# A graph-attention kernel: the one-hot of the targets made on ScalarE in two passes instead of on VectorE in one

### Which function is being tuned?

```python
h = jnp.maximum(_layernorm(x, axis=-1), 0.0)
z = h @ W.T
z_src = z[src]
z_dst = z[dst]
logits = z_src @ a_src + z_dst @ a_dst + e_feat @ a_e
e = jax.nn.leaky_relu(logits, ALPHA)
m = jax.ops.segment_max(e, dst, num_segments=N)
ex = jnp.exp(e - m[dst])
denom = jax.ops.segment_sum(ex, dst, num_segments=N)
alpha = ex / denom[dst]
h_out = jax.ops.segment_sum(alpha[:, None] * z_src, dst, num_segments=N)
return x + h_out
```

### What was edited?

VectorE compared each broadcast target with the window's node numbers (`is_equal`). Now ScalarE makes the absolute difference |node - dst| (`Abs` with scale -1 and the node number as bias) in a bf16 buffer `apart`, and from it relu(1 - apart), which is 1 where the two are equal and 0 elsewhere. The first pass stands in ScalarE's order after `agg`, the second after `aggT`. VectorE keeps the window's node numbers for it in `id_now`. The release of the input buffers (`prepared`) waits for the first pass.

```diff
         is_dst = sb("is_dst", [WN, GE + (LEFT + RIGHT) * CH], BF16)
+        apart = sb("apart", [WN, GE + (LEFT + RIGHT) * CH], BF16)
+        one_col = sb("one_col", [WN, 1], F32)
         d3_now = sb("d3_now", [WN, 2, 3, 3], BF16)
+        id_now = sb("id_now", [WN, 2, 3], F32)
...
                 def targets(k):
 
                     h = k.c % 2
-                    wait(pe, is_dst_made, k.times(1, 1))
+                    wait(pe, d3_kept, k.times(1, 1))
+                    wait(pe, is_dst_made, k.times(3, 3))
                     wait(pe, d_kept, k.times(1, -1))
...
+                views = ((slice(0, GE), slice(0, GE), 1),
+                         (slice(GE, GE + LEFT * CH), slice(0, LEFT * CH), 0),
+                         (slice(GE + LEFT * CH, None), slice(GE - RIGHT * CH, GE), 2))
+
+                def distances(k):
+
+                    h = k.c % 2
+                    n_loads = 4
+                    if has(k, 0, NW):
+                        act.wait_ge(loaded[h], 16 * n_loads * k.turns(2, 2))
+                    else:
+                        act.wait_ge(loaded[h], 16 * (n_loads * k.turns(2) + 2))
+                    wait(act, is_dst_made, k.times(3))
+                    wait(act, id_kept, k.times(1, 1))
+                    for to, of, w in views:
+                        nc.scalar.activation(apart[:, to], dst_bc[0:WN, h, of], ACT.Abs, scale=-1.0,
+                                             bias=id_now[:, h, w:w + 1]).then_inc(apart_made, 1)
+
+                def one_hots(k):
+
+                    wait(act, d_summed, k.times(1))
+                    act.wait_ge(apart_made, k.times(3, 3))
+                    for to, of, w in views:
+                        nc.scalar.activation(is_dst[:, to], apart[:, to], ACT.Relu, scale=-1.0,
+                                             bias=one_col[:]).then_inc(is_dst_made, 1)
+
...
                         nc.scalar.mul(agg[:], acc[:, h, 0:F], den[:, 1:2]).then_inc(agg_made, 1)
+                    if has(k, 1, NB):
+                        distances(k.plus(1))
+                    if has(k, -2, NW):
                         wait(act, agg_turned, k.times(1, -1))
                         wait(act, z_made, k.times(1, -2))
                         nc.scalar.copy(aggT[:].rearrange("p k n -> p (k n)"),
                                        aggT_ps[:].rearrange("p k n -> p (k n)")).then_inc(aggT_kept, 1)
+                    if has(k, 1, NB):
+                        one_hots(k.plus(1))
...
                     wait(dve, d_summed, k.times(1))
-                    for to, of, w in ((slice(0, GE), slice(0, GE), 1),
-                                      (slice(GE, GE + LEFT * CH), slice(0, LEFT * CH), 0),
-                                      (slice(GE + LEFT * CH, None), slice(GE - RIGHT * CH, GE), 2)):
-                        nc.vector.tensor_scalar(is_dst[:, to], dst_bc[0:WN, h, of],
-                                                node_id[:, bass.ds(k.times(1, w), 1)], None, ALU.is_equal)
-                    nc.vector.tensor_copy(d3_now[:, h], d3[:, bass.ds(k.times(1), 3), :]).then_inc(is_dst_made, 1)
+                    nc.vector.tensor_copy(id_now[:, h], node_id[:, bass.ds(k.times(1), 3)]).then_inc(id_kept, 1)
+                    nc.vector.tensor_copy(d3_now[:, h], d3[:, bass.ds(k.times(1), 3), :]).then_inc(d3_kept, 1)
...
                     dve.wait_ge(fall_made, k.times(2, 2))
-                    dve.sem_inc(prepared, 1)
...
                         nc.vector.tensor_tensor(o[:, h, :], z_ps[:], x_all[:, bass.ds(k.times(1, -2), 1), :]
                                                 .rearrange("p a f -> p (a f)"), ALU.add).then_inc(o_made, 1)
+                    if has(k, 1, NB):
+                        dve.wait_ge(apart_made, k.times(3, 6))
+                        dve.sem_inc(prepared, 1)
```

More of the change, by code:

```diff
@@ L700, in sorted_path @@
         r_wide_in = [sem(f"r_wide_in{h}") for h in range(2)]
+        one_set = sem("one_set")
+        apart_made = sem("apart_made")
         is_dst_made = sem("is_dst_made")
+        d3_kept = sem("d3_kept")
+        id_kept = sem("id_kept")
         d_summed = sem("d_summed")
@@ L932, in body @@
                     indices(Step(1))
+                    act.wait_ge(one_set, 1)
+                    distances(Step(0))
+                    one_hots(Step(0))
                     steps(act, one)
@@ L1039, in body @@
                 def body():
+                    nc.vector.memset(one_col[:], 1.0).then_inc(one_set, 1)
                     nc.vector.tensor_copy(ae_ps[:], ae_bc[:]).then_inc(ae_kept, 1)
@@ L1042, in body @@
                     prepare(Step(0))
+                    dve.wait_ge(apart_made, 3)
+                    dve.sem_inc(prepared, 1)
                     steps(dve, one)
```

### What did one profiled run look like?

How to read it: one execution, slowest core, us unless ns; L and a number is a source line. 1 busy time by engine, 2 the same in 40 slices (tenths; PEclk the granted TensorE clock), 3 DMA queues, 4 the chain that set the end, 5 groups by cost and what they waited for, 6 DMA issues and landing times.

```text
span 1207.5 us, 17329 instructions
## 1 busy us (share of the span) xinstructions
PE 951.4 (79%) x5001; PEld 786.6 (65%) x5001; DVE 789.4 (65%) x2672; ACT 113.2 (9%) x341; POOL 854.7 (71%) x881
## 2 busy tenths in 40 slices
PE   5821697788887888888789797897888878888787
PEld 5811576676776666767567676675666767667666
DVE  6823666666576666776667667666667666666654
ACT  5610000000000000000000000000000000000000
POOL 3337777777777777777777777777777777777750
PEclk8555799898899989899988989899989989989989
DMA  9777566566575665666657657566665665765630
GB/s 237 182 173 197 142 163 170 145 164 168 147 185 146 160 170 148 164 167 154 177 146 178 154 146 184 145 161 169 147 172 158 154 176 148 164 166 148 165 85 14
DMA packets 181335, 191.28 MB, mean 158 GB/s; under 512 B 130669, under 2 KB 146066, under 8 KB 181304
## 3 DMA queue, kind: packets, MB, share of 16 engines
q0 software_dynamic: 45376, 118.06, 37.9%
q1 hardware_dynamic: 132365, 71.41, 24.2%
q10 hardware_dynamic: 3572, 1.57, 0.6%
HBM read 177.41 MB, written 13.93 MB: 158 GB/s over the span
## 4 chain that ended last, share of the span: by engine, by line
POOL 59%; issue 20%; PE 9%; DMA 4%; DVE 1%; POOLq 0%; ACT 0%; PEldq 0%; DVEq 0%
POOL gathered_rows L803 59%; PE acc L844 8%; DMA gathered_rows<-node_table,index 4%; DVE wts L982 1%; PE turn_bank L858 1%; DVE r L992 0%; PE z_ps L875 0%; POOLq L801 0%; PE aggT_ps L866 0%; POOLq L747 0%; PEldq L851 0%; ACT agg L920 0%; POOLq L60 0%; POOLq L741 0%; ACT index L904 0%
## 5 line engine op out<-in xcount | busy, mean ns | idle before, releaser
L803 POOL DMA_INDIRECT gathered_rows<-node_table,index x850 | 830.1, 977 | 259.9 <-issue 254.5
L844 PE MATMUL acc<-gathered_rows,wts 125*125 125x257 f32 x2876 | 739.5, 417 | 0.5 <-DVE wts L982 0.5
L844 PEld LDWEIGHTS acc<-gathered_rows,wts 125*125 125x125 f32 x2876 | 582.1, 207 | 104.5 <-DVE wts L982 0.9
L982 DVE TENSOR_SCALAR wts<-iota,rel,ex 125x125 f32<-125x125 f32 x1438 | 373.2, 367 | 14.6 <-ACT ex L927 14.3
L858 PE MATMUL turn_bank<-ident,r 125*17 125x125 f32 x50 | 16.2, 323 | 173.0 <-DVE r L992 172.9
L1008 DVE TENSOR_TENSOR o<-z_ps,x_all 125x256 f32<-125x256 f32 x50 | 21.2, 425 | 179.7 <-PE z_ps L875 179.7
L858 PEld LDWEIGHTS turn_bank<-ident,r 125*17 125x17 f32 x50 | 4.9, 97 | 192.7 <-DVE r L992 152.8
L830 PEld LDWEIGHTS d_ps<-d_now,is_dst 125*125 125x125 bf16 x1452 | 94.9, 142 | 30.9 <-DVE d_now L955 25.6
L830 PE MATMUL d_ps<-d_now,is_dst 125*125 125x3 bf16 x1452 | 92.8, 198 | 25.0 <-DVE d_now L955 25.0
L992 DVE TENSOR_TENSOR r<-gathered_rows,ee 125x17 f32<-125x17 f32 x50 | 9.2, 184 | 141.2 <-DMA gathered_rows<-node_table,index 141.2
L953 DVE TENSOR_SCALAR is_dst<-dst_bc,node_id 125x2125 bf16<-125x2125 int16 x153 | 73.6, 538 | 10.7 <-DMA dst_wide<-dst_pad 8.3
(11 more groups left out here) (108 smaller groups left out, 445.2 us busy)
## 6 DMA issues: line engine op xcount, KB each, us to landing
dst_bc<-dst_pad SPq DMA_DIRECT2D x51, 531.2 KB
ef<-in_edge_attr SPq DMA_DIRECT2D x50, 476.0 KB
gathered_rows<-node_table,index POOLq DMA_INDIRECT x850
x_all<-in_x SPq DMA_DIRECT2D x10, 560.0 KB
out<-o SPq DMA_DIRECT2D x50, 112.0 KB
node_table<-hs POOLq DMA_DIRECT2D x4, 755.9 KB, 14.7
ef<-in_edge_attr SPq DMA_DIRECT2D x50, 55.2 KB
node_table<-hs POOLq DMA_DIRECT2D x5, 503.9 KB, 13.7
```

The source lines that it names most:

```text
L803: pool.indirect_dma_start(out=rows[:, s, j, :], **on_row(table, index[:, s, j:j + 1])).then_inc(gathered[s], 16)
L844: mm = nc.tensor.matmul(acc[:, w.c % 2, 0:F + 1], wts[:, n, :], rows[0:CH, chunk // G % UNROLL, chunk % G, 0:F + 1], start=(n == first), s ...
L982: ins = nc.vector.tensor_scalar(wts[:, n, :], iota[:, at:at + WN], rel[:, h, b:b + 1], ex[:, h, b:b + 1], ALU.is_equal, ALU.mult)
```

### What were the times without the change?

| what | before |
|---|---|
| median of 3 runs | 1211.43 us (1206.1 to 1213.27) |
| profiled execution: its time, its span | 1209.23 us, 1207.5 us |
| busy PE (TensorE matmul) | 951.4 us, 79% |
| busy DVE (VectorE) | 789.4 us, 65% |
| busy ACT (ScalarE) | 113.2 us, 9% |
| busy POOL (GpSimd) | 854.7 us, 71% |
| chain that ended last, by engine | POOL 59%, issue 20%, PE 9%, DMA 4% |
| TensorE's granted clock, mean | 0.876 of full speed |

### What happened to the run time?

About level: a run takes 0.44% less time than it did.

| | before | after |
|---|---|---|
| median | 1209.03 us (7 runs, 1206.1 to 1213.27) | 1205.4 us (7 runs, 1202.77 to 1206.1) |
| span of the profiled execution | 1207.5 us | 1203.9 us |
| busy DVE, busy ACT | 789.4 us, 113.2 us | 731.3 us, 473.5 us |
| busy PE | 951.4 us | 990.1 us |
| the 850 gathers, busy | 830.1 us | 823.5 us |

After over before is 0.9956, with a 95% interval of 0.9944 to 0.9967: 0.4% faster.

What follows compares the result with a forecast made beforehand. The prediction took GpSimd's gathers with their issue to set the pace, 21.7 us per step. From 1211 us it took 10 us for shorter gathers and added 4 us for the delay: 1205 us, range 1192 to 1232 us.

Steps and rivals of the forecast that it cites:

- GpSimd sets the step, and VectorE's freed time buys only waiting: Per step: GpSimd's 17 gathers take 21.7 us; taking 1.43 us of comparisons from VectorE by itself buys only more waiting.
- ScalarE's reads don't hold GpSimd up: GpSimd's gathers beside ScalarE's new passes: condition on which the estimated gain of 0.2 us per step rests.
- The gathers gain 0.2 us per step, 10 us in all: GpSimd's gathers: one starting beside the comparison takes 1.33 us, the mean is 0.98; without it 10 us are gained.
- A pass of ScalarE takes 3.3 us, up to 3.9 us: ScalarE's two one-hot passes over 3625 columns: 0.75 ns per column plus about 0.18 us for each of three instructions.
- The delay eats most of VectorE's 2.47 us of wait, not all: VectorE's wait before r: the targets' matmuls start 1 to 2 us later, using most of 2.47 us spare per step.
- The delay is paid once at the end, 2 us, and steps with less slack cost 2 us more: Kernel's end and tight steps: the targets' delay costs 2 us once, plus perhaps 2 us in steps with less slack.
- The strongest way to slower: ScalarE needs 4.5 us per pass, targets come over 3 us late, step about 22.3 us; slower by over 1%: 0.29.

### Why was the prediction right in its course, and where its sizes were off?

The main cause of the measured 0.4% is that GpSimd's gathers, which set the pace, no longer run beside VectorE's comparison: their busy time fell from 830.1 to 823.5 us. Three runs show it. With the comparison left on VectorE but in a slower form against PSUM, the gathers took 824.4 us and the kernel 1202.13 us, although VectorE was busy 133 us more. With the one-hot made in the first step alone they took 823.1 us and the kernel 1202.64 us. With the comparison put back beside ScalarE's passes, where it does not delay them, they took 835.3 us and the kernel 1217.67 us.

- *GpSimd sets the step, and VectorE's freed time buys only waiting.* Right: in the changed kernel the gathers wait for nothing but issue, and GpSimd with its issue holds 88% of the chain.
- *ScalarE's reads don't hold GpSimd up* (the forecast's condition). Right: the gathers took 823.5 us beside ScalarE's passes and 823.1 us where neither engine made the one-hot.
- *The gathers gain 0.2 us per step, 10 us in all.* The mechanism held, the size was too large: the row of gathers became 6.5 us shorter, 0.13 us per step. Summing in the two traces what each gather takes over the median of 0.954 us (0.953 after) gives 20.0 us before and 14.1 us after. The 88 gathers that overlap the comparison carried 10.6 us of it, so the 10 us were there. But of the others those that overlap the scans went from 3.0 to 5.9 us, and those that overlap VectorE's ef_a, its product with the edge features, from 0.0 to 2.0 us (beside the weight matrices it is 5.9 us in both). The scans now start 8.1 us behind r instead of 9.2 us (609.62 - 601.55, 612.96 - 603.78), beside another part of a gather. That the shift is what moved the collisions is read from the traces, not tested.
- *A pass of ScalarE takes 3.3 us, up to 3.9 us.* It took 3.68 us, and the targets' matmuls started 1.3 us and 0.8 us later behind r in the two steps compared; 1 to 2 us were forecast.
- *The delay eats most of VectorE's 2.47 us of wait, not all.* Right in sum: 0.83 us are left. But part of it went with TensorE's clock, which the prediction did not have: between 200 and 1150 us the granted clock is 0.89 where it was 0.91, the targets' matmuls took 0.35 us more per step (110.5 us in all instead of 92.8), and the 34 sums behind them took 9.33 and 10.44 us where they took 7.65 and 9.33 us. Nor was VectorE's wait the tightest reserve: TensorE's wait for r shrank from 173.0 to 38.5 us over 50 steps, to 0.77 us per step.
- *The delay is paid once at the end, 2 us, and steps with less slack cost 2 us more.* The first was 2.6 us: 41.7 us follow the last gather instead of 39.1. The second did not come: no gather waited for a slot of rows.
- *The strongest way to slower, the chain through ScalarE, TensorE and VectorE setting the step at some 1240 us.* It did not happen, but it was closer and dearer than that. With VectorE's comparison ahead of the copy of the node numbers, ScalarE's pass waited 0.53 and 0.35 us for that copy in two steps, and the kernel took 1290.8 to 1315.18 us; with one more ScalarE instruction of 2.07 us per step it took 1316.82 us in its one run. In the longest run of the first, 107 us are longer matmuls on TensorE (busy 1097.0 us instead of 990.1), a price that the forecast had no term for.

So the 1205 us came out of a gain that was sized 3.5 us too high, less 2 us that were never paid, and an end that cost 0.6 us and a start that cost 0.3 us more than it had; the profiled spans differ by 3.6 us where the sum had 6. The forecast counted from the first median of before, 1211.43 us; over all seven runs it is 1209.03 us. That 1205 us met 1205.4 us is in part luck: a fall of 6 us from a start 2.4 us too high lands beside a fall of 3.6 us from the right one.

### What carries over to other kernels?

When GpSimd's indirect DMAs set the pace, look in the timeline at which VectorE instructions run beside the long gathers; a slower form of such an instruction, with one operand in PSUM, can be faster for the kernel and needs no other engine. Work that moves to an idle engine is free only as far as the next consumer in program order waits anyway: measure the loop of every engine that takes part (here TensorE's, 20.5 and 22.2 us in two steps against GpSimd's 21.65 us), not only the wait that is easiest to see. A later start of TensorE's work can cost more than its length if the matmuls behind it run at a lower clock: here some 0.5 us per step on ScalarE cost about 2 us per step.

### What did the runs show of the hardware?

- TensorE's clock made a cliff. With VectorE's comparison put back ahead of the copy that ScalarE waits for, which cost ScalarE some 0.5 us of waiting per step, the kernel took 1290.8 to 1315.18 us instead of 1205.4 us. TensorE was idle about 2.3 us, the clock fell before that was over (0.87 over the stretch), and the 29 small matmuls of the targets ran wholly at half (1.2 GHz): 3.25 us instead of the 1.79 us of before. The sums behind them began at half clock as well and took 10.55 us instead of the 7.65 and 9.33 us of before. In the changed kernel, with 1.9 us of idle time, the targets still ran at 1.00 in one step and at 0.83 in the next. The length of the idle time does not settle it: with one more ScalarE instruction TensorE idled 3.92 us at full clock, and the targets behind it ran at 0.70.
- A VectorE instruction beside a gather stretches it by little and not always. The comparison's three instructions took 1.43 us, but the gathers beside it took 1.12 to 1.33 us instead of 0.95 us in three steps of before; of all 88 gathers that overlapped it, 51 were more than 0.05 us over the median and the longest took 1.44 us. A gather that ran beside the scans, whose inputs both lie in SBUF, took 1.24 us; that the scans stretched it is read from the overlap, not tested. With the comparison against PSUM, 207.2 us in all instead of 73.6, 200 gathers overlapped it, and they exceeded the median by 0.1 us in all.
